# A selective scan with routed experts: register loads without a second range check, a table written between levels, three moved steps on TensorE

## The chip, the cores and the metric

The kernel runs on one core of a Trainium2 chip. The metric is the device time of one execution in microseconds. The engines are TensorE (PE in the profile, PEld for its weight loads), VectorE (DVE), ScalarE (ACT), GpSimd (POOL) and SyncE (SP), each with a queue of its own that it works off in order; they wait for each other through semaphores.

## What is computed

The input is x, 32 sequences of 512 tokens with 256 channels, 16384 tokens in all. The layer adds to x a state-space branch and a routed branch, both of the normalised x:

```python
xn = layernorm(x)
# branch 1, per sequence
x_in, z = split(xn @ W_in.T)                  # 512 channels each
xc = silu(causal_conv4(x_in) + conv_b)
B, C, dt = split(xc @ W_x.T)                  # 64, 64, 1;  dt = softplus(dt)
h = exp(A * dt) * h + xc * (B * dt)           # over time, 512 x 64 states
y = (h @ C + xc * D) * silu(z)
y1 = y @ W_out.T
# branch 2, per token: the one expert with the largest logit
logits = xn @ gate_w + gate_b
e = argmax(softmax(logits))
y2 = xn @ expert_w[e] + expert_b[e]
out = x + y1 + y2
```

## The kernel before

The work goes over 16 pairs of sequences (`NPAIR`), 1024 tokens each. The queues are written out by hand, engine by engine, and each engine's program is a chain of `step(n, do_ab, do_cd)`: step n does stages C and D of pair n (the scan and its output) and stages A and B of pair n + 1 (turning x, projections, convolution, B, C, dt and logits). So there is one step with A and B alone, 15 with both, and a last one, for pair 15, with C and D alone.

The scan is done in blocks of 128 tokens by levels. Level l = 0 to 6 doubles the length over which tokens see each other: TensorE makes the scores of a level (L476, tile `level`), VectorE multiplies the grown half of B and C in `cb` by a decay (`next_decay`, L958) and then copies the level's scores under a mask into `gm` (`mask_level`, L835). Scores of level l wait for the decay and the mask of level l - 1. On TensorE the levels are put between 16 units of projection (L414, tiles `yout` and `proj`, six matmuls each): `SCORES_AT` puts level l behind unit 2(l - 1), `TURN_AT` puts the four turns of the second sequence's xc (L465) behind units 1, 3, 5 and 7, `STATE_AT` the turned keys (L484) behind unit 12 and the three block states (L493) behind units 13, 14 and 15. Then come the products y (L510, L517), the logits (L437), and the token products (L428, tile `stage`) that give B, C and raw dt. ScalarE copies those out of PSUM (`bc`, `raw_dt`, L735 and L736); then TensorE turns C (L444, bc), turns the logits (L451), makes the first part of the output (L537), turns B times dt (L444, bdt, made by GpSimd at L1120) and A times dt (L444, dta), and makes the rest of the output. ScalarE empties the `stage` banks in the order in which TensorE fills them (`staged`, L633).

Routing gives each token a row in a buffer sorted by expert. GpSimd scatters the normalised tokens (`xs_dram`) and the sums of branch 1 (`rs_dram`) into it by indirect DMA. After the step before last, VectorE computes a table `tile_i` of three rows of 136 entries (`NT`): for each tile of 128 sorted rows its first row, and the offsets of its expert's weights and bias. It clamps each entry: the row by the dummy row, the expert number by 7. For each of the 8 experts it runs three small operations (L1070, L1071, L1073). Before and after that stand the counts of tiles and the writing of the three rows. Only behind the table does VectorE's last step begin.

The tile loop comes last: 17 turns of 8 tiles (`TILE_RING`). SyncE loads tile r from both buffers as soon as its last output has been sent, TensorE turns it (L607, L608), ScalarE copies it, TensorE multiplies it by its expert's weights (L624), VectorE adds bias and sum (L1102, L1105), and GpSimd scatters the result to the output (L1194). Expert and rows are known at run time only, so SyncE, TensorE and VectorE each load eight entries of the table into registers at the head of a turn (`of_tiles`, L286). With the loads come words that check each register against a range.

Of the kernel before, what the change touches and what calls it, by code (L numbers as in the profile page):

```python
# [7 lines left out]
P = 128  # L8
# [5 lines left out]
ALU = mybir.AluOpType  # L14
# [5 lines left out]
DM = 256  # L20
# [3 lines left out]
E = 8  # L24
KB = L // P
QB = 2 * KB
# [10 lines left out]
B_LOGIT, B_BC, B_CT, B_LGT, B_BT, B_DT, B_RANK = 0, 2, 5, 6, 7, 8, 9  # L37
# [4 lines left out]
TURN_AT = {1: 0, 3: 1, 5: 2, 7: 3}  # L42
STATES = KB - 1
STATE_AT = 12
# [80 lines left out]
def mamba_moe(nc, x, w_in, w_x, w_out, conv, a_row, gate_w, gate_b, ew, eb, mask, ident_d, upper_d,  # L125
# [13 lines left out]
    with ExitStack() as ctx:  # L139
# [223 lines left out]
        def _(pe):  # L363
# [178 lines left out]
            def step(n, do_ab, do_cd):  # L542
# [10 lines left out]
                for u in range(16):  # L553
# [76 lines left out]
        def _(act):  # L630
# [66 lines left out]
            def step(n, do_ab, do_cd):  # L697
# [8 lines left out]
                for u in range(16):  # L706
# [4 lines left out]
                    if do_cd and u == STATE_AT:  # L711
                        staged(n, C_BK, bkt[:, :], bank(n, C_BK)[:, 0:STATES * P])
                    if do_cd and u > STATE_AT:
                        state_copy(n, u - STATE_AT - 1)
# [64 lines left out]
        def _(dve):  # L779
# [192 lines left out]

            def step(n, do_ab, do_cd, do_ln):
# [19 lines left out]
                if do_cd:  # L993
                    open_y(n, 0), gate_y(n, 0), open_y(n, 1), gate_y(n, 1)
                    open_y(n, 2), open_y(n, 3), gate_y(n, 2), gated_low(n, 0)
                    gate_y(n, 3), gated_low(n, 1), gated_low(n, 2), gated_low(n, 3)
                    open_y(n, 4), gate_y(n, 4), open_y(n, 5), gate_y(n, 5)
                    gated_low(n, 4), open_y(n, 6), gate_y(n, 6), gated_low(n, 5)
                    open_y(n, 7), gate_y(n, 7), gated_low(n, 6)
# [46 lines left out]
            ch = Chain(dve, table_step, Pair(0, 0), 0)  # L1046
            ch.k = 3
            ones_row, cnt, ntf, end = tmp[0][:, 0:E], tmp[0][:, E:2 * E], tmp[0][:, 2 * E:3 * E], tmp[0][:, 3 * E:4 * E]
            dve.wait_ge(pos_ready, NPAIR)
            dve.wait_ge(yout_full, YOUT * (NPAIR - 1))  # L1050
            ch.did(dve.memset(zero[:, 0:DM], 0.0))
            ch.did(dve.memset(zero[:, DM:XS_W], float(NO_TOKEN)))
            ch.did(dve.memset(ones_row, 1.0))
            ch.did(dve.tensor_tensor(cnt, base[:, :], base0, ALU.subtract))
            ch.last()
            dve.tensor_tensor(pad_i[:, :], base[:, :], pad_row, ALU.add).then_inc(pads_ready, 1)
            ch.did(dve.tensor_scalar(cnt_i[:, :], cnt, float(P - 1), None, ALU.add))
            ch.last()
            ch.did(dve.tensor_scalar(cnt_i[:, :], cnt_i[:, :], 7, None, ALU.arith_shift_right))
            ch.last()  # L1060
# [180 lines left out]
```

## Time and profile before

| | before |
|---|---|
| median of 3 executions | 1568.05 us (1566.64 to 1572.24) |
| profiled execution | 1569.2 us, span 1567.4 us |
| busy of the span | PE 91%, PEld 77%, DVE 74%, ACT 43%, POOL 34% |
| mean granted TensorE clock | 0.946 |
| chain that ended last | PE 79%, issue 9%, DVE 5%, ACT 3%, POOL 2% |
| scatter to the output, landing | 3.4 us (136 of them) |
| load of a tile, landing | 3.0 us (xs), 3.1 us (rs) |

Times are those of one profiled execution unless they are called a median. The granted clock is a share of 2.4 GHz; a share of 0.5 is 1.2 GHz. The busy share of an engine is an average over stages, and the stages differ: the pair loop fills most of the first 1250 us, the last pair and the hand-over some 75 us, the tile loop the rest. "issue" in the chain is time in which an engine waits for nothing that the profile shows, such as sequencer words.

### The profile page before, as it was taken

Reading aid. Unit: us, or ns where it says so; the run is one execution under the profiler, and the core shown is the slowest. Engines: PE = TensorE matmul, PEld = TensorE weight load, DVE = VectorE, ACT = ScalarE, POOL = GpSimd, SP = SyncE. Lnnn points to the kernel's source line nnn. Section 1 sums busy time; section 2 is a strip of 40 time slices with the busy share of each in tenths; the row PEclk is TensorE's granted clock in tenths of the full one; section 3 lists DMA queues with packets and bytes.
Section 4 is the critical chain, followed back from the end, with each engine's and each line's share of the span. In section 5 each row is a group of like instructions: output and inputs, shape, how many; then the busy total and the mean of one; then the engine's idle time right before and its main releaser. Section 6 shows DMA issues by size and latency. Waiting matters only on the chain.

```text
span 1567.4 us, 31909 instructions
## 1 busy us (share of the span) xinstructions
PE 1429.4 (91%) x10112; PEld 1200.2 (77%) x10113; DVE 1154.0 (74%) x2497; ACT 675.0 (43%) x1372; POOL 530.0 (34%) x595
## 2 busy tenths in 40 slices
PE   5699999999999999999999999999999967777876
PEld 4679797879797979797879797979797846566664
DVE  6678787878787878787878787878787745555543
ACT  4454545454535453545454535454545411122221
POOL 0303232322322232223232323232323271665555
PEclk9799999999999999999999999999999959888888
DMA  4010202020302030203030302030302062777775
GB/s 142 17 38 15 95 15 95 19 91 8 102 12 98 8 102 13 98 4 106 9 102 8 102 11 100 5 105 7 102 8 75 12 211 68 233 225 226 226 223 168
DMA packets 97421, 129.49 MB, mean 83 GB/s; under 512 B 12864, under 2 KB 84035, under 8 KB 97156
## 3 DMA queue, kind: packets, MB, share of 16 engines
q1 hardware_dynamic: 77604, 74.85, 15.7%
q0 software_dynamic: 19680, 52.79, 9.3%
q8 instruction: 89, 1.46, 0.4%
q14 instruction: 48, 0.39, 0.1%
HBM read 74.83 MB, written 53.81 MB: 82 GB/s over the span
## 4 chain that ended last, share of the span: by engine, by line
PE 79%; issue 9%; DVE 5%; ACT 3%; POOL 2%; DMA 1%; SPq 1%; DVEq 0%; POOLq 0%; ACTq 0%
PE proj L414 12%; PE yout L537 11%; PE yout L414 11%; PE level L476 8%; PE stage L428 6%; PE yout L624 5%; PE stage L493 3%; PE stage L465 3%; PE yout L510 3%; PE level L624 3%; PE proj L510 3%; PE proj L394 2%; PE stage L437 2%; PE yout L517 1%; PE stage L444 1%
## 5 line engine op out<-in xcount | busy, mean ns | idle before, releaser
L814 DVE SCALAR_TENSOR_TENSOR xc<-proj,convs,xc 128x511 f32<-128x511 f32 (+2 forms) x192 | 143.3, 746 | 39.0 <-ACT xc L651 34.4
L1194 POOL DMA_INDIRECT out_x<-xc,pos x136 | 135.2, 994 | 100.6 <-DVE pos L1099 61.0
L1138 POOL DMA_INDIRECT xs_dram<-xn,pos x128 | 130.6, 1020 | 109.1 <-DVE pos L943 75.0
L537 PE MATMUL yout<-wout_hi,gy_hi 128*128 128x256 f32 x512 | 155.1, 303 | 8.1 <-DVE gy_lo L861 8.1
L476 PEld LDWEIGHTS level<-cb 64*128 64x128 f32 x1792 | 115.3, 197 | 60.0 <-issue 53.6
L476 PE MATMUL level<-cb 64*128 64x64 f32 x1792 | 130.9, 288 | 23.4 <-DVE gm L835 15.0
L814 DVE SCALAR_TENSOR_TENSOR xc<-yout,convs,xc 128x511 f32<-128x511 f32 (+2 forms) x192 | 143.1, 745 | 10.6 <-ACT xc L651 6.1
L537 PE MATMUL yout<-wout_hi,gy_lo 128*128 128x256 f32 x512 | 150.8, 295 | 0.0
L537 PE MATMUL yout<-wout_lo,gy_hi 128*128 128x256 f32 x512 | 150.6, 294 | 0.0
L958 DVE TENSOR_TENSOR cb<-cb,tots 128x512 f32<-128x512 f32 x112 | 77.8, 694 | 98.8 <-PE level L476 98.8
L1138 POOL DMA_INDIRECT rs_dram<-res,pos x128 | 125.1, 977 | 66.2 <-issue 37.8
L1113 POOL TENSOR_SCALAR var_eps<-mv 128x8 f32<-128x8 f32 x16 | 3.9, 241 | 423.3 <-DVE mv L788 423.3
L775 ACT ACTIVATE xc<-proj 128x256 f32<-128x256 f32 x136 | 50.6, 383 | 196.7 <-PE proj L608 195.6
L1120 POOL TENSOR_TENSOR bdt<-bc,sp 128x512 f32<-128x512 f32 x16 | 24.8, 1548 | 302.7 <-DVE sp L898 302.7
L428 PE MATMUL stage<-wx,xc 128*128 128x129 f32 x1024 | 120.2, 278 | 2.8 <-ACT lgt L633 2.8
L428 PEld LDWEIGHTS stage<-wx,xc 128*128 128x128 f32 x1024 | 117.2, 193 | 5.0 <-issue 3.2
L861 DVE TENSOR_TENSOR gy_lo<-gz,gy_hi 128x512 fp32r<-128x512 f32 x128 | 97.9, 786 | 26.9 <-ACT gy_hi L672 26.8
L414 PE MATMUL proj<-xt_hi,win_hi 128*128 128x512 f32 x256 | 111.3, 435 | 0.0
L414 PE MATMUL yout<-xt_hi,win_hi 128*128 128x512 f32 x256 | 111.3, 435 | 0.0
L537 PEld LDWEIGHTS yout<-wout_hi,gy_hi 128*128 128x128 f32 x512 | 103.6, 202 | 8.5 <-issue 8.2
L537 PEld LDWEIGHTS yout<-wout_hi,gy_lo 128*128 128x128 f32 x512 | 103.8, 203 | 0.0
L537 PEld LDWEIGHTS yout<-wout_lo,gy_hi 128*128 128x128 f32 x512 | 103.8, 203 | 0.0
(167 smaller groups left out, 3483.5 us busy)
## 6 DMA issues: line engine op xcount, KB each, us to landing
xn<-xs_dram SPq DMA_DIRECT2D x136, 128.5 KB, 3.0
xc<-rs_dram SPq DMA_DIRECT2D x136, 128.0 KB, 3.1
xn<-in_x SPq DMA_DIRECT2D x16, 1024.0 KB, 8.1
res<-in_x SPq DMA_DIRECT2D x16, 1024.0 KB, 5.8
out_x<-xc,pos POOLq DMA_INDIRECT x136, 3.4
xs_dram<-xn,pos POOLq DMA_INDIRECT x128
rs_dram<-res,pos POOLq DMA_INDIRECT x128, 2.4
xc<-in_ew SPq DMA_DIRECT2D x1, 2048.0 KB, 18.4
```

The lines of the kernel that those rows point to most:

```text
L414: ins = pe.matmul(ps[:, :], wi[:, k, w], xi[:, k, ab, :], start=(n == 0), stop=(n == 3 * KD - 1))
L428: ins = pe.matmul(ps[:, s * w:(s + 1) * w], blk(xc[m.par], ab, j)[:, c, :], wx[:, c, :], start=(c == 0), stop=(c == CD - 1))
L476: ins = pe.matmul(level_bank[ab][:, j * P:j * P + P // 2], left, right, start=True, stop=True)
L510: pe.matmul(unit_bank[v][:, j * P:(j + 1) * P], xct[:, ab, j, c * P:(c + 1) * P], gm[:, ab, j * P:(j + 1) * P], start=(j == 0), stop=False ...
L537: ins = pe.matmul(ps[:, s * DM:(s + 1) * DM], g[:, c, :], w[:, c, :], start=(k == 0), stop=(k == 3 * CD - 1))
L624: ins = pe.matmul(py[:, 0:DM], xt_t[r % 2][:, k * P:(k + 1) * P], ew_sb[:, bass.ds(col[r] + k * DM, DM)], start=(k == 0), stop=(k == KD - 1))
L775: act.activation(xt_t[r % 2], proj_bank[r % 2][:, 0:DM], ACT.Copy).then_inc(t_copied, 1)
L814: ins = dve.scalar_tensor_tensor(out_c[:, s:L], unit_bank[u % 4][:, 0:L - s], convs[:, c, DC - 1 - s:DC - s], out_c[:, s:L], ALU.mult, ALU ...
L861: dve.tensor_tensor(gy_lo[n.par][:, c, ab, :], g, gy_hi[n.par][:, c, ab, :].bitcast(F32), ALU.subtract).then_inc(gated, 1)
L958: dve.tensor_tensor(grown, grown, other, ALU.mult).then_inc(kq_ready, 1)
L1138: pool.indirect_dma_start(dst, bass.IndirectOffsetOnAxis(ap=pos[pair.par][:, q:q + 1], axis=0), rows_sb[:, q, :], None).then_inc(sent, 16)
L1194: pool.indirect_dma_start(out[:, :], bass.IndirectOffsetOnAxis(ap=tok_i[r], axis=0), rs_t[r], None, bounds_check=T - 1, oob_is_err=False). ...
```

## The change

Five edits, in the order of the diff:

1. The turns of xc go behind units 0, 2, 4 and 6, right behind the scores of levels 1 to 4. Block states 1 and 2 both go behind unit 14. ScalarE's copies move with them.
2. `of_tiles` tells the builder to leave out the run-time range check of the loaded registers.
3. TensorE turns the logits ahead of C, and ScalarE copies them ahead of C.
4. In the tile loop TensorE turns tile 0 of a turn ahead of its register load.
5. On VectorE the table is cut in pieces that stand between the levels of the last pair. `tiles_of_experts` (the clearing of rows, the counts and the row of pads), `ends_of_experts`, `count_expert` and `write_table` hold the same operations as before; `first_outputs` is the old text as a function.

```diff
--- before.py
+++ after.py
-TURN_AT = {1: 0, 3: 1, 5: 2, 7: 3}
+TURN_AT = {0: 0, 2: 1, 4: 2, 6: 3}
 STATES = KB - 1
-STATE_AT = 12
+KEYS_AT = 12
+STATES_AT = {13: (0,), 14: (1, 2)}
...
-            return nc.values_load_multi_w_load_instructions(tile_i[0:1, bass.ds(first, TILE_RING)], engines=[engine],
-                                                            min_val=0, max_val=most)[1]
+            return nc.values_load_multi_w_load_instructions(
+                tile_i[0:1, bass.ds(first, TILE_RING)], engines=[engine], min_val=0, max_val=most,
+                skip_runtime_bounds_check_because="VectorE clamps every entry of tile_i to its table's range")[1]
...
                     if do_cd and u in TURN_AT:
                         turn_xc(n, 1, TURN_AT[u])
-                    if do_cd and u == STATE_AT:
+                    if do_cd and u == KEYS_AT:
                         turn_keys(n)
-                    if do_cd and u > STATE_AT:
-                        block_state(n, u - STATE_AT - 1)
+                    if do_cd and u in STATES_AT:
+                        for j in STATES_AT[u]:
+                            block_state(n, j)
...
                 if do_ab:
+                    turn_logits(m)
                     after(pe, stage_copied, m.count(STAGE, B_BC + 3))
                     turn_states(m, B_CT, bc[:, 1, :, :])
-                    turn_logits(m)
...
             with pe.Fori(0, NT // TILE_RING) as i:
-                col = of_tiles(mybir.EngineType.PE, i * TILE_RING + NT, (E - 1) * KD * DM)
                 pe.wait_ge(xs_got[0], i * 16 + 16)
                 turn_tile(0)
+                col = of_tiles(mybir.EngineType.PE, i * TILE_RING + NT, (E - 1) * KD * DM)
...
+                    staged(m, B_LGT, lg[:, :, :], bank(m, B_LGT)[:, 0:QB * E].rearrange("p (q e) -> p q e", e=E))
                     after(act, yout_full, m.plus(-1).count(YOUT, 2 * CD))
                     staged(m, B_CT, cb[:, 0, :], bank(m, B_CT)[:, :])
-                    staged(m, B_LGT, lg[:, :, :], bank(m, B_LGT)[:, 0:QB * E].rearrange("p (q e) -> p q e", e=E))
...
+            def count_expert(ch, e):
                 ch.last()
                 ch.did(dve.scalar_tensor_tensor(e_j, tile_no, end[:, e:e + 1], e_j, ALU.is_ge, ALU.add))
                 ch.did(dve.tensor_scalar(t3, tile_no, end[:, e:e + 1], ntf[:, e:e + 1], ALU.is_ge, ALU.mult))
                 ch.last()
                 ch.did(dve.tensor_tensor(first, first, t3, ALU.add))
...
+            def last_step(n):
+                next_decay(n, 0)
+                mask_level(n, 0)
+                ch = tiles_of_experts()
+                for l in range(1, LEVELS):
+                    next_decay(n, l)
+                    mask_level(n, l)
+                    if l == 1:
+                        ends_of_experts(ch)
+                    elif l < LEVELS - 1:
+                        count_expert(ch, 2 * l - 4), count_expert(ch, 2 * l - 3)
+                write_table(ch)
+                carry_states(n)
+                first_outputs(n)
+                gated_low(n, 7)
+                for o in range(QB // 2):
+                    add_residual(n, o)
+
+            last_step(Pair(0, NPAIR - 1))
```

On TensorE, around the projection units 0 and 1 of a step with both halves, there stood before (`yout<-xt..` is unit 0 and 1 of the projection, `level` the scores of level 1, `stage<-ident,xc` a turn of xc, whose last three of four are not shown apart from the first):

```order
L414 MATMUL yout<-xt_hi,win_lo 128x512
L476 MATMUL level<-cb 128x64 [waits level_done,kq_ready]
L476 MATMUL level<-cb 128x64 x7
L414 MATMUL yout<-xt_hi,win_hi 128x512
L414 MATMUL yout<-xt_lo,win_hi 128x512
L414 MATMUL yout<-xt_hi,win_lo 128x512
L414 MATMUL yout<-xt_hi,win_hi 128x512
L414 MATMUL yout<-xt_lo,win_hi 128x512
L414 MATMUL yout<-xt_hi,win_lo 128x512
L465 MATMUL stage<-ident,xc 128x128 [waits stage_copied]
L465 MATMUL stage<-ident,xc 128x128 x3
```

And now:

```order
L416 MATMUL yout<-xt_hi,win_lo 128x512
L478 MATMUL level<-cb 128x64 [waits level_done,kq_ready]
L478 MATMUL level<-cb 128x64 x7
L467 MATMUL stage<-ident,xc 128x128 [waits stage_copied]
L467 MATMUL stage<-ident,xc 128x128 x3
L416 MATMUL yout<-xt_hi,win_hi 128x512
L416 MATMUL yout<-xt_lo,win_hi 128x512
```

The turn went ahead of the six matmuls of unit 1.

On TensorE, at the head of a turn of the tile loop, there stood before (`ISA` rows are sequencer words; the sixteen are eight register operations and eight assertions, and `proj<-ident,xn` is a half of a turned tile):

```order
L286 TENSOR_LOAD tile_i
L286 ISA x16
L612 ISA
L607 MATMUL proj<-ident,xn 128x128 [waits xs_got0]
L608 MATMUL proj<-ident,xn 128x128
L607 MATMUL proj<-ident,xn 128x128 [waits xs_got1]
L608 MATMUL proj<-ident,xn 128x128
```

And now:

```order
L610 MATMUL proj<-ident,xn 128x128 [waits xs_got0]
L611 MATMUL proj<-ident,xn 128x128
L287 ISA
L287 TENSOR_LOAD tile_i
L610 MATMUL proj<-ident,xn 128x128 [waits xs_got1]
L611 MATMUL proj<-ident,xn 128x128
```

The sixteen words are gone, here and on VectorE and SyncE, and tile 0 is turned ahead of the load.

On VectorE, behind the step before last, there stood before (`gz` holds the table's work rows, `cb` and `gm` are the level's; this is the end of the table and the first two levels):

```order
L1086 MEMSET signal 1x1 [waits table_step]
L958 TENSOR_TENSOR cb<-cb,tots 128x2x256 [waits level_full]
L835 COPY_PREDICATED gm<-masks,level 128x512 [waits large_ready,level_full,gm_cleared]
L958 TENSOR_TENSOR cb<-cb,tots 128x2x128x2 [waits tots_ready,level_full]
L835 COPY_PREDICATED gm<-masks,level 128x256x2 [waits large_ready,level_full,level_done]
```

And now, from the decay of level 2 of the last pair on:

```order
L962 TENSOR_TENSOR cb<-cb,tots 128x2x64x4 [waits tots_ready,level_full]
L839 COPY_PREDICATED gm<-masks,level 128x128x4 [waits large_ready,level_full,level_done]
L1083 SCALAR_TENSOR_TENSOR gz<-rows,gz 128x136 [waits table_step]
L1084 TENSOR_SCALAR gz<-rows,gz 128x136
L1086 TENSOR_TENSOR gz<-gz 128x136 [waits table_step]
L1083 SCALAR_TENSOR_TENSOR gz<-rows,gz 128x136 [waits table_step]
L1084 TENSOR_SCALAR gz<-rows,gz 128x136
L1086 TENSOR_TENSOR gz<-gz 128x136 [waits table_step]
L962 TENSOR_TENSOR cb<-cb,tots 128x2x32x8 [waits tots_ready,level_full]
```

Two experts are counted between a mask and the next decay, in four such places.

## Rows read from the trace of the kernel before

**Rows 1.** Stages: stretch, us, busy of PE, PEld, DVE, ACT, POOL, clock, DMA, GB/s.
```profile
170.00:1090.00 920.00, 897.39 (x6797) 760.16 (x6796) 747.53 (x1492) 450.90 (x897) 267.08 (x309) 0.98 0.16 54
...
1370.00:1540.00 170.00, 133.99 (x602) 106.87 (x601) 84.34 (x301) 36.85 (x100) 97.52 (x99) 0.87 0.72 226
```

**Rows 2.** Chain that ended last, one pair: start us, us, engine, tile, line.
```profile
1094.74 0.60 PE proj L394 x4
...
1098.14 0.87 PE proj L394 x8
...
1101.44 1.58 PE yout L414 x6
...
1103.46 1.39 PE proj L414 x6
...
1134.27 1.98 PE yout L510 x16
...
1141.64 1.78 PE yout L510 x16
```

**Rows 3.** The same chain, behind the token products.
```profile
1155.36 1.88 PE stage L451 x16
...
1157.23 4.57 PE yout L537 x24
...
1162.68 5.67 PE yout L537 x48
```

**Rows 4.** Timeline of PE: start us, us, operation, idle before and releaser; two pairs.
```profile
1083.94 0.65 PE L444 MATMUL stage<-ident,bdt 128*128 128x128 f32 x4 [0.39 <-POOL bdt L1120]
...
1154.70 0.66 PE L444 MATMUL stage<-ident,bc 128*128 128x128 f32 x4 [0.60 <-ACT raw_dt L736]
```

**Rows 5.** Timeline of DVE, table and first levels of the last pair.
```profile
1249.71 0.27 DVE L1051 MEMSET gz<- 128x256 f32 x1
...
1251.48 0.36 DVE L1070 SCALAR_TENSOR_TENSOR gz<-rows,gz 128x136 f32<-128x136 f32 x1
...
1259.83 0.30 DVE L1075 TENSOR_TENSOR gz<-rows,gz 128x136 f32<-128x136 f32 x1
...
1261.46 0.69 DVE L958 TENSOR_TENSOR cb<-cb,tots 128x512 f32<-128x512 f32 x1
...
1265.50 0.69 DVE L958 TENSOR_TENSOR cb<-cb,tots 128x512 f32<-128x512 f32 x1 [2.15 <-PE level L476]
```

**Rows 6.** Timeline of PE, the last pair.
```profile
1248.91 1.11 PE L476 MATMUL level<-cb 64*128 64x64 f32 x16
...
1263.49 1.97 PE L476 MATMUL level<-cb 64*128 64x64 f32 x16 [11.06 <-DVE gm L835]
...
1285.70 5.29 PE L493 MATMUL stage<-xct,bkt 128*64 128x512 f32 x12 [0.58 <-ACT bkt L633]
```

**Rows 7.** Timeline of PE around one turn's end in the tile loop.
```profile
1404.98 1.89 PE L624 MATMUL level<-xc 128*128 x8
...
1409.39 0.33 PE L607 MATMUL proj<-ident,xn 128*128 128x128 f32 x1 [2.52 <-issue]
...
1410.38 2.07 PE L624 MATMUL yout<-xc 128*128 x4 [0.34 <-ACT xc L775]
```

**Rows 8.** Line L286, words on PE's sequencer: ns min/median/max, first and last.
```profile
L286 PEldq FUSED_REGOPS  x136: 146/146/165, 1323.1 to 1547.0; - x136
```

**Rows 9.** Timeline of POOL, scatters of the tile loop, its first and last turns.
```profile
1332.93 1.23 POOL L1194 DMA_INDIRECT out_x<-xc,pos  x1 [5.54 <-DVE xc L1105]
...
1342.21 0.99 POOL L1194 DMA_INDIRECT out_x<-xc,pos  x1 [0.30 <-issue]
...
1344.26 0.98 POOL L1194 DMA_INDIRECT out_x<-xc,pos  x1 [1.06 <-DVE pos L1099]
...
1552.06 0.98 POOL L1194 DMA_INDIRECT out_x<-xc,pos  x1 [4.70 <-DVE pos L1099]
```

**Rows 10.** Timeline of DVE, a sum in the tile loop.
```profile
1405.03 0.42 DVE L1105 TENSOR_TENSOR xc<-yout,xc 128x256 f32<-128x256 f32 x1 [0.27 <-PE yout L624]
```

More of the change, by code:

```diff
@@ L36 @@
 STAGE = STAGE_B + STAGE_C
[L37 removed]
+B_LOGIT, B_BC, B_LGT, B_CT, B_BT, B_DT, B_RANK = 0, 2, 5, 6, 7, 8, 9
 C_TRA, C_TRB, C_BK, C_ST = 10, 14, 18, 19
@@ L710, in step @@
                         xct_copy(n, 1, TURN_AT[u])
-                    if do_cd and u == STATE_AT:
+                    if do_cd and u == KEYS_AT:
                         staged(n, C_BK, bkt[:, :], bank(n, C_BK)[:, 0:STATES * P])
-                    if do_cd and u > STATE_AT:
-                        state_copy(n, u - STATE_AT - 1)
+                    if do_cd and u in STATES_AT:
+                        for j in STATES_AT[u]:
+                            state_copy(n, j)
                 if do_ab:
@@ L1044, in _ @@
             step(Pair(0, NPAIR - 2), True, True, False)
[L1046 to L1060, printed above, removed]
-            ch.did(dve.tensor_copy(ntf, cnt_i[:, :]))
-            ch.last()
@@ L1063, in _, with tiles_of_experts @@
-            ch.did(dve.tensor_tensor_scan(end, ones_row, ntf, 0.0, ALU.mult, ALU.add))
-            ch.last()
-            e_j, first, t3 = tmp[1], tmp[2], tmp[3]
-            ch.did(dve.memset(e_j, 0.0))
-            ch.did(dve.memset(first, 0.0))
-            for e in range(E):
+            ones_row, cnt, ntf, end = (tmp[0][:, k * E:(k + 1) * E] for k in range(4))
+            e_j, first, t3 = tmp[1], tmp[2], tmp[3]
+            def tiles_of_experts():
+                ch = Chain(dve, table_step, Pair(0, 0), 0)
+                ch.k = 3
+                dve.wait_ge(pos_ready, NPAIR)
+                dve.wait_ge(yout_full, YOUT * (NPAIR - 1))
+                ch.did(dve.memset(zero[:, 0:DM], 0.0))
+                ch.did(dve.memset(zero[:, DM:XS_W], float(NO_TOKEN)))
+                ch.did(dve.memset(ones_row, 1.0))
+                ch.did(dve.memset(e_j, 0.0))
+                ch.did(dve.memset(first, 0.0))
+                ch.did(dve.tensor_tensor(cnt, base[:, :], base0, ALU.subtract))
+                ch.last()
+                dve.tensor_tensor(pad_i[:, :], base[:, :], pad_row, ALU.add).then_inc(pads_ready, 1)
+                ch.did(dve.tensor_scalar(cnt_i[:, :], cnt, float(P - 1), None, ALU.add))
+                return ch
@@ L1069, in _, with ends_of_experts @@
+            def ends_of_experts(ch):
+                ch.last()
+                ch.did(dve.tensor_scalar(cnt_i[:, :], cnt_i[:, :], 7, None, ALU.arith_shift_right))
+                ch.last()
+                ch.did(dve.tensor_copy(ntf, cnt_i[:, :]))
+                ch.last()
+                ch.did(dve.tensor_tensor_scan(end, ones_row, ntf, 0.0, ALU.mult, ALU.add))
+            def count_expert(ch, e):
                 ch.last()
@@ L1073, in _ @@
                 ch.did(dve.tensor_tensor(first, first, t3, ALU.add))
-            ch.last()
-            ch.did(dve.tensor_tensor(t3, tile_no, first, ALU.subtract))
-            ch.did(dve.tensor_scalar(tmp[4], e_j, float(CAP), None, ALU.mult))
-            ch.did(dve.tensor_scalar(tmp[5], e_j, float(E - 1), float(KD * DM), ALU.min, ALU.mult))
-            ch.did(dve.tensor_scalar(tmp[6], e_j, float(E - 1), float(DM), ALU.min, ALU.mult))
-            ch.last()
-            ch.did(dve.scalar_tensor_tensor(t3, t3, float(P), tmp[4], ALU.mult, ALU.add))
@@ L1081, in _, with write_table @@
-            ch.last()
-            ch.did(dve.tensor_scalar(tile_i[0:1, 0:NT], t3[0:1, :], float(DUMMY), None, ALU.min))
-            ch.did(dve.tensor_copy(tile_i[0:1, NT:2 * NT], tmp[5][0:1, :]))
-            ch.did(dve.tensor_copy(tile_i[0:1, 2 * NT:3 * NT], tmp[6][0:1, :]))
-            ch.last()
-            dve.memset(signal[:, 0:1], 0.0).then_inc(table_ready, 1)
-            step(Pair(0, NPAIR - 1), False, True, False)
+            def write_table(ch):
+                ch.last()
+                ch.did(dve.tensor_tensor(t3, tile_no, first, ALU.subtract))
+                ch.did(dve.tensor_scalar(tmp[4], e_j, float(CAP), None, ALU.mult))
+                ch.did(dve.tensor_scalar(tmp[5], e_j, float(E - 1), float(KD * DM), ALU.min, ALU.mult))
+                ch.did(dve.tensor_scalar(tmp[6], e_j, float(E - 1), float(DM), ALU.min, ALU.mult))
+                ch.last()
+                ch.did(dve.scalar_tensor_tensor(t3, t3, float(P), tmp[4], ALU.mult, ALU.add))
+                ch.last()
+                ch.did(dve.tensor_scalar(tile_i[0:1, 0:NT], t3[0:1, :], float(DUMMY), None, ALU.min))
+                ch.did(dve.tensor_copy(tile_i[0:1, NT:2 * NT], tmp[5][0:1, :]))
+                ch.did(dve.tensor_copy(tile_i[0:1, 2 * NT:3 * NT], tmp[6][0:1, :]))
+                ch.last()
+                dve.memset(signal[:, 0:1], 0.0).then_inc(table_ready, 1)
```

14 lines of the change are left out of this document (8 added, 6 removed).

## The prediction

> **What bounds the kernel now.** I read the busy time by stage first. From 170 to 1090 us, the loop over pairs, TensorE works 897.39 of 920.00 us; from 1370 to 1540, the loop over the sorted tiles, only 133.99 of 170.00, with the DMA engines at 0.72 [rows 1]. So the first stage pays for TensorE's own time and for little else, and the last one pays for waits. The chain of work that ended last, for one pair, shows what TensorE's pieces cost beside each other [rows 2, 3]. The timeline of VectorE and of TensorE in the last pair shows who holds whom there [rows 5, 6]. In the loop over tiles I read the timeline of TensorE around one turn of the loop, the rows of the line that loads the table into registers, and GpSimd's output scatters, which give the period [rows 7 to 9].
>
> **The loop over tiles: no second range check, first tile turned ahead of the load.** It has 17 turns of 8 tiles. GpSimd's first scatter of a turn stands at 1332.93, then 1344.26, and that of the last turn at 1552.06 [rows 9]: a first period of 11.33 us and then 15 periods of (1552.06 - 1344.26)/15 = 13.85. At a turn's end TensorE's last product begins at 1404.98 and lasts 1.89, so it ends at 1406.87; the first transpose of the next turn comes at 1409.39 after 2.52 us idle, the first product at 1410.38 [rows 7]. What lies between is the register load and eight pairs of a register operation of 146 ns and a short assertion (8 x 0.146 = 1.2 us at least, more with what each costs to start) [rows 8]; the order shows that just these sixteen words go. The load itself fits beside the last products, which are queued, so I count nearly the whole 2.52 as the sixteen words. Turned ahead of the load, tile 0 is also copied by ScalarE while the registers come. TensorE's gap of 1410.38 - 1406.87 = 3.51 us shrinks to the transposes, ScalarE's copy and the hand-over between them. Before, these and the transposes of tile 1 took 1410.38 - 1409.39 = 0.99; I take 0.8. By TensorE alone the period would fall by 2.7, to 11.1.
>
> Its clock may give more. The mean granted clock in this stage is 0.87 [rows 1], a mixture of 1.0 (2.4 GHz) and 0.5 (1.2 GHz), and the low part lies behind the gap: the first product of a turn, four matmuls, takes 2.07 where eight took 1.89 at the end of the turn before [rows 7]. After a gap of 0.8 it need not fall; then TensorE alone would need under 10 us.
>
> But two others stand close below. GpSimd issues a scatter in 0.99 us and is idle 0.30 before each [rows 9]: 8 x 1.29 = 10.3 us a turn. The DMA engines are busy 0.72 of 13.85 = 10.0 us a turn [rows 1]. And a tile buffer is a ring of eight: it is scattered, loaded again, turned, multiplied, added to, and scattered again, which is one period too. The first period, 11.33, went that way: tiles 0 to 7 were loaded from the start and SyncE had already read its registers, so no range check stood in its chain, though TensorE's clock was low in it. I take 11.3 for the other 15, since the loop's traffic makes landings longer (against) and the clock will be higher (for). Ends: 10.5 (GpSimd's pace and a little) and 12.3. Saving 15 x (13.85 - 11.3) = **38.3 us** (23 to 50). The words also go on VectorE and SyncE; there their time lies beside TensorE's and brings nothing of its own, but without it TensorE would wait for them: VectorE's are as long.
>
> **The last pair: the table between the levels.** Before, VectorE makes the whole table from 1249.71 to 1261.46 and only then touches level 0 of the last pair, though TensorE's scores for it were there at 1248.91 + 1.11 = 1250.02 [rows 5, 6]. TensorE has 11.06 us of idle time for it [rows 6]. Now VectorE takes level 0 at 1250.0: 11.4 us earlier. The table's pieces move into the gaps in which VectorE waits for scores, 2.15 us each [rows 5]. They fit: the start of the table up to the first expert is 1251.48 - 1249.71 = 1.8 us, spread over two gaps, and the eight experts take 1259.83 - 1251.48 = 8.35, so 2.09 for the two of a gap. The last part, 1261.46 - 1259.83 = 1.6 us, stands behind level 6, where TensorE makes block states for 5.29 us [rows 6] and VectorE has nothing to do. All behind it on VectorE, SyncE and GpSimd: the row of pads is ready some 2 us later, but GpSimd takes it after sixteen scatters that end later still; the tile loads wait for those pads, long before the last pair's output is there. So the last pair and everything after it move by **11.4 us**. Ends: 10.4 if each gap is overrun by the hand-over, 13 if TensorE's clock, at 1.2 GHz in this stretch before, stays high for the first levels, since there is no 11 us hole ahead of them (sixteen score matmuls take 1.97 behind the hole and 1.11 ahead of it [rows 6]).
>
> **The pair loop, 15 pairs.** (a) Logits ahead of C. The transposes of C wait 0.60 us for ScalarE's raw_dt in each pair [rows 4]; the turn of the logits, 1.88 us, needs nothing of that copy and now covers it. Next on TensorE are 24 matmuls of the output and then bdt, which GpSimd makes. In the pair shown the output part ran at half clock, 4.57 us where 48 such matmuls take 5.67 at full [rows 3], so bdt was ready and 0.60 is won. In a pair at full clock TensorE already waits 0.39 us for bdt [rows 4]: there the 0.60 turns into a longer wait and nothing is won. The chain of waits holds L451 in 9 of the 15 pairs (the row shown is one), so 9 x 0.60 = **5.4 us**. Ends 0 and 9, the upper if a shorter quiet stretch keeps the clock up in some of the nine; a fall costs 4.57 - 2.84 = 1.7 us.
>
> (b) Block states 1 and 2 together. After a block state the y products take 1.98, after other work 1.78 [rows 2]; the pair of blocks pays such a return once less: 15 x 0.20 = **3.0 us**. Ends 0 and 5. The cover: ScalarE's copies of states 1 and 2 now both stand ahead of the gate of unit 15, so the gate comes one copy later; y needs it only for the last of its four units, behind three quarters of products. Without that cover it would cost the one copy in each pair.
>
> (c) Turned x in a level's place. Six projection matmuls take 1.58 behind scores and 1.39 behind a turn [rows 2], so a turn put between them takes a switch of 0.19 from the projection. But the turn now pays for standing behind scores: in the pair's start four transposes behind scores take 0.60 where eight elsewhere take 0.87, so 0.44 for four: 0.16 more [rows 2]. Left are 0.03 to 0.04 for each of 60 turns: **2.4 us**. Ends 0 and 6. The stage banks do not make it wait: a turn needs the copy of two bank uses before, and that was made some microseconds earlier.
>
> **Sum.** 38.3 + 11.4 + 5.4 + 3.0 + 2.4 = 60.5 us. The profiled execution took 1569.2 us (span 1567.4), 1.15 above the median of 1568.05; 1569.2 - 60.5 = 1508.7, or **1507.5** beside the median.
>
> **Rivals.**
> - *The ring stretches.* With 10.0 us of DMA work in each turn of 11.3 the engines are 88% busy and landings grow; the period stops near 12.3 to 12.8. For it: DMA share 0.72 already [rows 1]. Against: the first period of 11.33 [rows 9]. Tail saving about 20, sum 42: 1526. Chance 0.20.
> - *Only GpSimd's pace is left.* Clock stays high, period 10.5, saving 50; sum 72: 1496. Chance 0.13.
> - *GpSimd is held by VectorE.* VectorE's sum has two inputs and takes 0.42 us [rows 10]; if each scatter had to wait for one, a turn would be 8 x (1.29 + 0.42) = 13.7 and the tail would save 2: sum 24, 1544. Against: the scatter at 1342.21 has just 0.30 ahead of it with such work around [rows 9]. Chance 0.03.
> - *The pair loop gives back.* If the new order makes the clock fall in all 15 pairs, 6 x 1.7 = 10 us are lost and (b), (c) bring nothing: sum 45, 1523. Chance 0.05.
> - *Slower.* A turn right behind the scores makes ScalarE copy it ahead of the next gate; should TensorE have to wait for that copy in the next unit, each of 60 turns would have to lose 1.0 us before the sum of 60.5 is gone: 1570 to 1575. The copy was made two units ahead of need, so I give it 0.02.
>
> [...]
>
> **How the numbers follow.** Forecast 0.57, own range 1500 to 1516 (periods of 10.9 to 11.8). The range of **1489 to 1531** takes in the GpSimd pace with every upper end of the pair loop, and the stretched ring; outside are the third and fifth rivals and the edges of the others. A change under 0.5% (7.8 us) is what I count as no change; all cases but the last are far beyond it: faster 0.97, same 0.01, slower 0.02.
>
> **What would show it.** Right: 15 periods of scatters of about 11.3 us; TensorE's idle time at a turn under 1 us and no sixteen words; in the last pair VectorE's level 0 right behind the last residual, gaps under 0.5 us, TensorE's hole of 11.06 gone; L444 of bc without a wait; bdt waited for in more pairs, at about 1 us. Wrong: periods near 13.7 with another releaser, SyncE waiting for scatters, landings over 4 us, or projection groups that stay at 1.58 with dearer turns.

## The result, and the profile of the changed kernel

The changed kernel took 1502.2 us (median of 4 runs, 1500.57 to 1504.6) where the kernel before took 1569.98 in the same series (median of 4, 1566.64 to 1572.24): a ratio of 0.9571, 95% interval 0.9546 to 0.9596. The forecast was 1507.5 with a range of 1489 to 1531. The profiled execution took 1501.55 us (span 1499.3), so 67.65 less than that of before. Where they went, read at three marks in both traces (the logits' turn of the last pair, the first output scatter, the first scatter of the last turn):

| stretch | before, us | after, us | saved | forecast |
|---|---|---|---|---|
| start to the logits' turn of the last pair | 1232.92 | 1209.42 | 23.5 | 10.8 |
| from there to the first output scatter | 100.01 | 87.35 | 12.7 | 11.4 |
| to the first scatter of the last turn | 219.13 | 187.93 | 31.2 | 38.3 |
| the end, and what lies around the span | 17.14 | 16.85 | 0.3 | - |

So the total is near the forecast partly by luck: the pair loop gave 12.7 us more than its share and the tile loop 7.1 less. Of the first stretch's 23.5 us, 2.4 lie ahead of the first turn of the logits (it stands at 57.39 before and at 54.96 after); in the traces of the other kernels below it stands anywhere from 55.1 to 59.8, so they are not the edits'. The stretches, in the columns of [rows 1]; the second now stands from 1310 to 1480:

```profile
170.00:1090.00 920.00, 890.53 (x6934) 761.25 (x6932) 762.37 (x1518) 464.42 (x920) 277.48 (x321) 1.00 0.17 56
1310.00:1480.00 170.00, 149.94 (x700) 106.69 (x699) 97.83 (x348) 44.48 (x116) 116.32 (x116) 0.99 0.85 265
```

TensorE's granted clock is 1.00 in the pair loop (0.98 before), and although TensorE is less busy there it does more instructions in the same 920 us. In the tile loop the clock went from 0.87 to 0.99 and the DMA engines from 0.72 busy to 0.85.

**Pair loop.** The timeline of TensorE behind the token products of one pair:

```profile
1057.14 1.95 PE L453 MATMUL stage<-both,lgt 40*128 40x8 f32 x16
1059.02 0.66 PE L446 MATMUL stage<-ident,bc 128*128 128x128 f32 x4
...
1063.83 0.65 PE L446 MATMUL stage<-ident,bdt 128*128 128x128 f32 x4 [1.31 <-POOL bdt L1151]
```

C (bc) has no wait where it had 0.60 us [rows 4] (0.60 to 0.68 over all pairs); bdt, which was waited for 0.38 to 0.61 us in six pairs and not at all in nine, is now waited for in every pair, 1.26 to 1.43 us. The chain that ended last shows one cycle of two projection units, to be laid beside [rows 2]:

```profile
1093.48 1.04 PE level L478 x16
1094.52 0.59 PE stage L467 x4
1095.11 1.39 PE proj L416 x6
1096.50 1.38 PE yout L416 x6
...
1110.31 1.87 PE stage L495 x8
1112.18 1.59 PE proj L416 x6
1113.77 1.78 PE yout L512 x16
```

**Last pair.** VectorE's levels 0 and 1, with the first piece of the table between them:

```profile
1226.89 0.69 DVE L962 TENSOR_TENSOR cb<-cb,tots 128x512 f32<-128x512 f32 x1 [0.36 <-PE level L478]
1227.50 1.30 DVE L839 COPY_PREDICATED gm<-masks,level 128x512 f32<-128x512 uint8 x1
1228.78 0.27 DVE L1062 MEMSET gz<- 128x256 f32 x1
...
1229.52 0.16 DVE L1070 TENSOR_SCALAR cnt_i<-gz 128x8 int32<-128x8 f32 x1
1230.35 0.69 DVE L962 TENSOR_TENSOR cb<-cb,tots 128x512 f32<-128x512 f32 x1 [0.66 <-PE level L478]
```

Level 0 stands right behind the last residual (which ended at 1226.53), and the pieces leave gaps of 0.23 to 0.82 us where there were 2.15 [rows 5]. From the logits' turn to level 0 it is 11.1 us less than before (17.47 for 28.54), and from level 0 to the first output scatter 1.6 less (69.88 for 71.47).

**Tile loop.** GpSimd's scatters, as in [rows 9]: the first of turns 1, 2 and 17.

```profile
1296.77 1.24 POOL L1225 DMA_INDIRECT out_x<-xc,pos  x1 [5.64 <-DVE xc L1136]
...
1307.34 0.98 POOL L1225 DMA_INDIRECT out_x<-xc,pos  x1 [0.30 <-issue]
...
1484.70 0.98 POOL L1225 DMA_INDIRECT out_x<-xc,pos  x1 [0.66 <-issue]
```

15 periods of (1484.70 - 1307.34)/15 = 11.82 us, where there were 13.85. TensorE around one turn's end, to be laid beside [rows 7]:

```profile
1418.99 1.89 PE L627 MATMUL level<-xc 128*128 x8
...
1421.26 0.33 PE L610 MATMUL proj<-ident,xn 128*128 128x128 f32 x1 [0.16 <-DMA xn<-xs_dram]
1421.43 0.27 PE L611 MATMUL proj<-ident,xn 128*128 128x128 f32 x1
1421.66 0.69 PE L627 MATMUL yout<-xc 128*128 x2
```

From the last product's end (1420.88) to the next product are 0.78 us, 3.51 in the turn shown of before. But a new wait stands inside the turns. The list of waits from 1320 to 1460 (engine, line, tile and releaser: us in total, times, longest) has TensorE's weight loads waiting for tiles, and the chain that ended last goes through two landings in each trip round the ring:

```profile
PEld proj L610 <- DMA xn<-xs_dram: 36.3, 61, 1.2
```

```profile
1396.06 3.65 DMA out_x<-xc,pos
...
1399.86 3.60 DMA xn<-xs_dram
1403.46 0.04 issue
1403.50 0.33 PE proj L610
...
1408.28 0.44 DVE xc L1136
...
1408.91 3.85 DMA out_x<-xc,pos
```

### The profile page after: what moved, and what is told of

The parts are those of the page before. It is cut to its first block, busy times and chain, and to the rows that moved or that the text cites. A ratio compares the mean times of both kernels' runs of the same rounds, so it can differ in the third digit from the quotient of the medians.

```text
span 1499.3 us, 31093 instructions
## 1 busy us (share of the span) xinstructions
PE 1386.7 (92%) x10112; PEld 1160.6 (77%) x10113; DVE 1154.1 (77%) x2497; ACT 681.7 (45%) x1372; POOL 530.0 (35%) x595
## 4 chain that ended last, share of the span: by engine, by line
PE 65%; issue 13%; DVE 8%; DMA 7%; ACT 3%; POOL 3%; DVEq 0%; POOLq 0%; SPq 0%; ACTq 0%
PE proj L416 12%; PE yout L416 11%; PE yout L539 9%; PE level L478 8%; PE stage L430 4%; PE stage L467 4%; DMA out_x<-xc,pos 3%; PE stage L495 3%; DMA xn<-xs_dram 3%; PE yout L512 2%; PE proj L512 2%; PE proj L396 2%; POOL bdt L1151 2%; PE yout L627 1%; DVE stats L787 1%
## 5 line engine op out<-in xcount | busy, mean ns | idle before, releaser
L539 PE MATMUL yout<-wout_hi,gy_hi 128*128 128x256 f32 x512 | 148.6, 290 | 8.1 <-DVE gy_lo L865 8.1
L539 PE MATMUL yout<-wout_hi,gy_lo 128*128 128x256 f32 x512 | 144.6, 282 | 0.0
L539 PE MATMUL yout<-wout_lo,gy_hi 128*128 128x256 f32 x512 | 144.3, 282 | 0.0
L1169 POOL DMA_INDIRECT rs_dram<-res,pos x128 | 124.0, 969 | 52.5 <-issue 37.8
L962 DVE TENSOR_TENSOR cb<-cb,tots 128x512 f32<-128x512 f32 x112 | 77.6, 693 | 83.6 <-PE level L478 80.5
L416 PE MATMUL proj<-xt_hi,win_hi 128*128 128x512 f32 x256 | 107.9, 422 | 0.0
L416 PE MATMUL yout<-xt_hi,win_hi 128*128 128x512 f32 x256 | 107.9, 421 | 0.0
L539 PEld LDWEIGHTS yout<-wout_hi,gy_hi 128*128 128x128 f32 x512 | 97.2, 190 | 8.9 <-issue 8.3
L416 PE MATMUL yout<-xt_hi,win_lo 128*128 128x512 f32 x256 | 101.4, 396 | 0.0
L416 PE MATMUL proj<-xt_hi,win_lo 128*128 128x512 f32 x256 | 100.8, 394 | 0.0
```

The lines of the kernel that those rows point to most:

```text
L416: ins = pe.matmul(ps[:, :], wi[:, k, w], xi[:, k, ab, :], start=(n == 0), stop=(n == 3 * KD - 1))
L539: ins = pe.matmul(ps[:, s * DM:(s + 1) * DM], g[:, c, :], w[:, c, :], start=(k == 0), stop=(k == 3 * CD - 1))
L962: dve.tensor_tensor(grown, grown, other, ALU.mult).then_inc(kq_ready, 1)
L1169: pool.indirect_dma_start(dst, bass.IndirectOffsetOnAxis(ap=pos[pair.par][:, q:q + 1], axis=0), rows_sb[:, q, :], None).then_inc(sent, 16)
```

## Experiments

Ratios are to the kernel before, run on the same chip in the same series, with a 95% interval. The changed kernel was not run again in these series, whose medians of the kernel before go from 1566.5 to 1569.9 us, so a difference to its 1502.2 is good to some 3 us. "Low stretches" are places from 90 us to 1240 us where the granted clock is 0.5 (1.2 GHz); each costs 1.7 us of full-clock work, and one of double length counts as two. The pair loop's body holds two pairs; at its end, the jump, TensorE's queue jumps back, five times in all, and stops for 1.5 us each time (7.5 in 5, before and in p_logits). How far pairs are apart is taken from one turn of the logits to the next.

**t_skip** and **t_turn**: the two halves of the tile loop's change, each alone on the kernel before.

```
 of_tiles:  return nc.values_load_multi_...(tile_i[...], ..., max_val=most,
+               skip_runtime_bounds_check_because=...)[1]
```

> The kernel before with the range check of the tile registers left out and nothing else. My theory: the sixteen words of a turn (eight register operations of 146 ns and eight assertions) are most of TensorE's 2.52 us stop, so the period falls from 13.85 to 11.7 to 12.0 us and 15 periods save 28 to 32 us: 1536 to 1540 us. A rival: the words run beside queued products and the late first transpose is what costs; then at most 10 us are saved, 1558 or more.

Measured 1537.23 us, 0.9803 (0.9781 to 0.9825); period (1521.97 - 1342.78)/15 = 11.95 us. As expected: 28.5 of the changed kernel's 30.5 us in these periods are the range check's. What is left lies within what traces differ by: with the changed tile loop the period is 11.82 in the changed kernel, 11.71 in a_logits_back and 11.99 in a_bdt_late.

```
+                pe.wait_ge(xs_got[0], i * 16 + 16)
+                turn_tile(0)
                 col = of_tiles(mybir.EngineType.PE, ...)
-                pe.wait_ge(xs_got[0], i * 16 + 16)
-                turn_tile(0)
```

> The kernel before with tile 0 turned ahead of TensorE's register read, the check kept. My theory: the words still stop the products, only the transposes and ScalarE's copy come off the gap of 3.51 us, 0.7 to 1.0 us a turn, 15 turns: 10 to 15 us saved, 1553 to 1558 us. A rival: VectorE's own sixteen words, which are as long, then hold TensorE in place of the turn and nothing measurable is saved, 1565 or more.

Measured 1567.95 us, 1.0004 (0.9988 to 1.0019); period 13.70. My theory fell: the time is the rival's, its reason only in part. The list of waits from 1360 to 1520 of this kernel, same columns as above:

```profile
DVE pos L1099 <- issue: 35.0, 11, 3.4
...
PE proj L607 <- issue: 30.1, 12, 3.0
...
PE proj L607 <- DMA xn<-xs_dram: 5.1, 5, 1.4
```

TensorE's stop is as long as before (30.1 and 32.1 us over 12 turns; it now stands ahead of tile 1's transposes, since the words still block the queue there), and so is VectorE's, 3.2 us a turn. No wait of TensorE for VectorE is in the list, as the rival had it; GpSimd's scatters wait for VectorE as long as before (40.3 and 42.3 us). What the earlier transposes give is met by a wait for loads that the kernel before does not have in this stretch. SyncE's own sixteen words stand ahead of a load, as the chain that ended last shows:

```profile
1414.90 0.53 SPq L286
...
1418.77 2.40 DMA xn<-xs_dram
1421.16 1.70 issue
1422.86 0.47 PE proj L607
```

Behind the landing at 1421.16 TensorE's own words still take 1.70 us. In t_skip VectorE's stop is 11.3 us in 14 turns, and the loads are waited for instead:

```profile
PE proj L608 <- DMA xn<-xs_dram: 14.8, 32, 1.4
...
DVE pos L1100 <- issue: 11.3, 14, 1.1
```

**t_table**: the table between the levels, alone on the kernel before (`last_step` in place of the table and the last `step`).

> The kernel before with the table of tiles made between the levels of the last pair and nothing else. My theory: level 0 starts 11.4 us earlier and all behind it follows: 11 to 13 us saved, 1555 to 1557 us, with the first output scatter of the tile loop earlier by as much. A rival: the tile loads, which wait for the table, start too late for it and the tile loop's head takes back half of it or more: 1561 us or more.

Measured 1553.58 us, 0.9926 (0.9898 to 0.9954), which is 11.6 us by the ratio and 12.9 by the medians; the first output scatter comes at 1320.03 instead of 1332.93. As expected.

**p_logits**: the logits ahead of C, alone on the kernel before; ScalarE's copies change places with them.

```
+                    turn_logits(m)
                     after(pe, stage_copied, m.count(STAGE, B_BC + 3))
                     turn_states(m, B_CT, bc[:, 1, :, :])
-                    turn_logits(m)
```

> The kernel before with the logits turned ahead of C and nothing else. After the result I hold that the pair loop gained some 16 to 20 us, more than the 10.8 forecast, because TensorE's granted clock no longer falls. Theory one: the reordered stretch alone does that. Then the low-clock stretches of the pair loop are gone in this kernel too, also those at the loop's jump, and it saves 12 to 18 us: 1550 to 1556. Theory two, that of the forecast: only a wait of 0.60 us is covered in nine pairs, the falls at the loop's jump stay, 5 to 7 us saved: 1561 to 1563. Theory three: the falls left because of the turned x and the merged states; then this one saves under 3 us.

Measured 1557.28 us, 0.9936 (0.9916 to 0.9955): 10 us, between the first two theories in time, and with the first in its mark: the low stretches are nearly gone.

| kernel | low stretches (lost full-clock us) | behind the logits | at the jump |
|---|---|---|---|
| before | 14 (24) | 9 | 5 |
| t_skip, t_turn, t_table | 15, 15, 14 (24 to 26) | 13, 12, 11 | 2, 3, 3 |
| p_turns, p_units | 12, 12 (20) | 9, 8 | 3, 4 |
| a_logits_back | 12 (20) | 8 | 4 |
| p_logits | 3 (5) | 2 | 1 |
| changed kernel | 1 (2) | 0 | 1 |
| a_xs_early, a_no_rs, a_out_apart (the changed kernel's pair loop) | 3, 4, 4 (5 to 7) | 1, 1, 1 | 2, 3, 3 |
| a_bdt_late, a_best | 3, 3 (5) | 0, 0 | 3, 3 |

Not in the table is the last pair, where the clock is low for 34 us from 1256.6 before and for 20.5 us from 1233.9 in the changed kernel. Behind the logits the order decides: 8 to 13 in the seven traces with C first, 0 to 2 in the seven with the logits first. At the jump it is 2 to 5 against 1 to 3, and the kernel before has the most of all, the changed kernel and p_logits the fewest: part of what the two main traces differ by there is the draw of one execution.

**p_units** and **p_turns**: the turned x in a level's place with and without the merged block states, on the kernel before; **a_logits_back**: the changed kernel with p_logits' edit undone.

```
-TURN_AT = {1: 0, 3: 1, 5: 2, 7: 3}
+TURN_AT = {0: 0, 2: 1, 4: 2, 6: 3}
-STATE_AT = 12
+KEYS_AT = 12
+STATES_AT = {13: (0,), 14: (1, 2)}     # p_units only
```

> The kernel before with the turned x in a level's place and block states 1 and 2 together, nothing else. The forecast had 5.4 us for the two; the changed kernel less the kernel with the logits alone turned ahead leaves 8.5 us over 14 pairs. Theory one: they are worth that by themselves, about 0.6 us a pair, and TensorE's low-clock stretches stay as many as before (13 to 15 in the pair loop): 1557 to 1561 us. Theory two: the two add up only once the low stretches are gone; then this kernel saves under 4 us, 1563 or more. Theory three: they take low stretches away as well, under 8 of them, and save over 12 us.

Measured 1558.05 us, 0.9941 (0.9917 to 0.9965), 9 us.

> The kernel before with the turned x in a level's place and nothing else (the block states stay apart). The two together saved about 9 us where 2.4 and 3.0 were forecast. Theory one: the turned x is the one that was sized too small; TensorE leaves fewer switches between kinds of work than the row of four transposes suggested, 0.10 us a turn or more: this kernel saves 5 to 7 us, 1560 to 1562. Theory two: the merged states were sized too small; then this one saves 2 to 3 us, 1564 to 1565.

Measured 1562.93 us, 0.9953 (0.9936 to 0.997), 7 us.

> The changed kernel with C turned ahead of the logits again, as before. Theory one (the order of these two is what kept the clock up): low-clock stretches are back behind the logits' turn, 10 or more in the pair loop, and it is 9 to 13 us slower than the changed kernel: 1511 to 1515 us. Theory two (several edits each keep the clock up): under 6 low stretches, 3 to 6 us slower, 1505 to 1508.

Measured 1511.53 us, 0.9634 (0.9606 to 0.9663), 9 to 10 above the changed kernel, with 12 low stretches. The first theory of p_units and of a_logits_back holds in time. p_turns lies between its two: it saves 7 us with an interval of 5 to 10, and its trace shows 0.07 us a turn where theory one had 0.10, beside two low stretches fewer. The traces split the two edits better. Pairs inside the loop, without a low stretch, are 77.1 us apart before, 76.8 with the turned x, 76.5 with both. So 0.3 us a pair each, 9 us together. The order of logits and C changes nothing in such pairs (77.1 before and in p_logits). It takes out the low stretches behind the logits. One there costs 0.7 us before (pairs 77.8 apart) and nothing in p_logits (77.1 with one and without), where it stands in place of the wait of 1.4 us for bdt. At the loop's jump it costs about 1.5: the five pairs of the kernel before that hold a jump are 78.3 us apart with no low stretch, 80.3, 80.6 and 80.5 with one at the jump and one behind the logits, and 81.5 with two at the jump; in p_logits they are 78.3 or 78.4 but for one of 80.2. The stretch at the jump in the pair of 81.5, in the columns of [rows 1], of the kernel before and then of the changed one:

```profile
307.00:314.00 7.00, 6.50 (x38) 6.01 (x39) 3.29 (x4) 2.50 (x5) 5.39 (x6) 0.55 0.29 101
```

```profile
302.00:309.00 7.00, 6.42 (x56) 5.51 (x56) 4.29 (x6) 4.13 (x8) 5.25 (x6) 1.00 0.32 109
```

38 matmuls at clock 0.55 against 56 at 1.00.

By the ratios the parts alone save 31 (t_skip), 0 (t_turn), 12 (t_table), 10 (p_logits) and 9 us (p_units), 61 together of the changed kernel's 67. No run assigns the other 6.

**a_xs_early**, **a_no_rs** and **a_out_apart**: what holds the tile loop at 11.8 us, all on the changed kernel.

```
-                    sp_eng.wait_ge(out_sent[r], i * 16 + 16)
-                    load_xs(row[r], r)
-                    load_rs(row[r], r)
+                    # r up to 12: tile r's rows once turned and their numbers copied
+                    sp_eng.wait_ge(t_turned, ...); sp_eng.wait_ge(t_tok, ...); load_xs(row[r], r)
+                    # the residual rows four tiles later
+                    sp_eng.wait_ge(out_sent[r - 4], ...); load_rs(row[r - 4], r - 4)
```

> The changed kernel with a tile's rows loaded again as soon as they are turned and their numbers copied, four tiles ahead of the residual rows, which still wait for the output scatter. Theory one: the period of 11.82 us is one trip round the ring, scatter landing 3.8 and load landing 3.55 in it; with the load out of the trip the next bound is GpSimd's 8 x 1.29 = 10.3, so the period is 10.4 to 10.9 and 14 to 21 us are saved against the changed kernel: 1481 to 1488. Theory two: the DMA engines, 0.85 busy, are the bound; landings grow by what is taken off the trip, the period stays over 11.4, under 6 us saved, 1496 or more.

Measured 1507.61 us, 0.9617 (0.9589 to 0.9646); period (1488.83 - 1309.98)/15 = 11.92. No faster than the changed kernel, against my first theory. But the chain that ended last does not point to the second either:

```profile
1379.06 4.08 DMA out_x<-xc,pos
...
1390.72 3.49 DMA xc<-rs_dram
...
1402.94 3.75 DMA out_x<-xc,pos
...
1414.03 3.56 DMA xc<-rs_dram
```

The residual rows are loaded into the buffer that the scatter reads, so the trip still has both landings, with rs in place of xs. The experiment had taken the wrong load out. It also had VectorE wait for a tile's residual rows before it copies the tile's numbers (the scatter before must be done with them), and the next load of xs waits for that copy, so even this load was not free of the trip.

```
                     sp_eng.wait_ge(out_sent[r], i * 16 + 16)
                     load_xs(row[r], r)
-                    load_rs(row[r], r)
```

This kernel leaves out the loads of the residual rows behind the first eight tiles, so its output is not the layer's.

> The changed kernel without the loads of the residual rows after the first eight tiles; later tiles add to what stands in the buffer, so the output is not the reference's. A third of the loop's DMA work is gone and the ring trip has the same members. If the traffic makes the landings long, they fall to 3.0 us or less each and the period to 10.3 to 10.8 (GpSimd's pace). If the landings are latency that traffic does not change, the period stays within 0.4 us of 11.8.

Measured 1487.62 us (2 runs), 0.9486 (0.9451 to 0.9522); period (1472.01 - 1311.62)/15 = 10.69. The DMA list from 1310 to 1470 has for each kernel the median from issue to landing, of the changed kernel and then of this one:

```profile
xn<-xs_dram SPq DMA_DIRECT2D x109, 128.5 KB, 3.3
```

```profile
xn<-xs_dram SPq DMA_DIRECT2D x119, 128.5 KB, 2.2
out_x<-xc,pos POOLq DMA_INDIRECT x121, 2.7
```

With the DMA engines 0.64 busy instead of 0.85 a load lands in 2.2 us instead of 3.3. The Trainium skill, DMA: Bandwidth & Descriptors, section "Latency and other measured facts", says that a DMA's fixed cost is mostly access latency to memory and shrinks with lighter load; the two rows agree in direction. They do not tell such a latency from the time that a load spends behind the loads that are gone.

```
-    dve.tensor_tensor(rs_t[r], prod[r % 4][:, 0:DM], rs_t[r], ALU.add).then_inc(t_sum, 1)
+    dve.tensor_tensor(out_t[r], prod[r % 4][:, 0:DM], rs_t[r], ALU.add).then_inc(t_sum, 1)
 SyncE, both loads of slot r:
-    sp_eng.wait_ge(out_sent[r], i * 16 + 16)
+    sp_eng.wait_ge(t_sum, i * TILE_RING + (r + 5))
```

VectorE waits for the scatter of a turn ago (from the second turn on), and the scatters read out_t.

> The changed kernel with the tile loop's sums written to eight buffers of their own, so that loads of a slot wait for TensorE and VectorE and no longer for the output scatter; no trip has more than one landing of each kind. Theory one: the trip with two landings (3.8 and 3.5 us) is what bound at 11.8; now GpSimd's 8 x 1.29 us and the DMA engines' 10.0 us of work are left: period 10.4 to 10.9, 14 to 21 us saved against the changed kernel, 1481 to 1488. Theory two: the DMA traffic itself is the bound; the period stays over 11.4, under 6 us saved.

Measured 1485.89 us, 0.9468 (0.9452 to 0.9483), 16 us under the changed kernel; period (1469.59 - 1312.54)/15 = 10.47. The stretch from 1310 to 1470:

```profile
1310.00:1470.00 160.00, 150.10 (x756) 116.65 (x754) 114.58 (x375) 48.02 (x125) 122.82 (x123) 1.00 0.94 302
```

All loads are back and the period is no longer than without a third of them, so it was not the DMA engines' throughput that bound at 11.82, but a trip with two landings in it, which are longer where there is more traffic (a_no_rs).

**a_bdt_late**: the changed kernel with 24 matmuls of the output ahead of bdt's turn; **a_best**: this and a_out_apart together.

```
+                if do_cd:
+                    product_out(n, 1)
                 if do_ab:
                     after(pe, bdt_ready, m.count(1, 1))
 ...
-                    product_out(n, 1), product_out(n, 2)
+                    product_out(n, 2)
```

> The changed kernel with the second part of the output product (24 matmuls, 2.84 us) ahead of the turn of bdt. Theory one: TensorE's wait of 1.3 to 1.4 us for GpSimd's bdt, which the changed kernel has in every pair, is covered, and what depends on the turned states has room: 15 x 1.0 to 1.35 = 15 to 20 us saved, 1482 to 1487. Theory two: the decays, which GpSimd makes from the states' turn, are needed at the next pair's start, so the stop there (1.46 us) grows by what is saved here: under 4 us, 1498 or more. Theory three: ScalarE turns to the tables and copies later and the clock falls again: slower.

Measured 1484.01 us, 0.9454 (0.9438 to 0.947), 18 us under the changed kernel. Pairs inside the loop are 74.8 us apart (76.5), and TensorE no longer waits for bdt.

> The changed kernel with both: the second part of the output product ahead of bdt's turn, and the tile loop's sums in buffers of their own. The two lie in different stages, so by my theory they add: 18 and 16 us off the changed kernel's 1502.2, 1466 to 1470 us, with the pair loop at some 75 us a pair and the tile loop at 10.6 to 10.9 us a turn. Rival: a faster pair loop leaves the last pair's scatters and the loads of the tiles closer together and the tile loop's head gives back some: 1471 to 1478.

Measured 1464.38 us (1461.75 to 1465.25), 0.9324 (0.9303 to 0.9346): 37.8 under the changed kernel by the medians (38.8 by the ratios), where the two alone give 34.5. So nothing of either is lost when they are together; the 3 to 4 us beyond their sum, and the 1.6 below the expected range, no run explains. Pairs are 74.8 us apart and turns take (1449.28 - 1291.50)/15 = 10.52.

## Why the prediction came out near, step by step

**Tile loop, 38.3 forecast, 31.2 measured.** The edits did what was said: the sixteen words are gone, TensorE's gap at the turn shown is 0.78 us for the 0.8 taken, and its clock stays up. Two steps missed. The period was taken at 11.3 from the first one [rows 9] and is 11.82: the first period takes 10.57 us now (11.33 before), near GpSimd's pace, on tiles that were loaded ahead; the later trips have a scatter's landing of 3.4 to 4.0 us and a load's of 3.2 to 4.0 in them. The rival "the ring stretches" named this mechanism and oversized it (12.3 to 12.8); a_no_rs and a_out_apart show it. Second, the forecast counted on tile 0's turn to take 3.51 to 0.8 together with the words; t_turn shows that by itself it is worth nothing, and together with the words no more shows than 15 x (11.95 - 11.82), 2 us, which is within the scatter of these periods. TensorE's shorter gap at the turn is spent again in waits for the tiles.

**Last pair, 11.4 forecast, 12.7 in the traces and 12 to 13 in t_table.** Right in mechanism and near in size: 11.1 us are level 0's earlier start. The other 1.6 come behind it, where two of the gaps (0.66 and 0.82 us) are over the 0.5 that was forecast, and the clock is low for 20.5 us instead of 34; the runs do not say how much of the 1.6 is the clock's.

**(a) Logits ahead of C, 5.4 forecast, 10 measured by p_logits (11.6 between its trace and that of before, over 14 pairs).** The cover of 0.60 us was right, and so was that a full-clock pair gains nothing, since bdt is waited for. The nine pairs that the chain gave are just the nine that have a low stretch behind the logits; at 0.7 us they are 6, near the 5.4. The upper end took 1.7 us for each fall that goes away; that is too much, since without the fall TensorE waits for bdt (1.26 to 1.43 us). The step that missed is a term held at nothing: the falls at the loop's jump. Five stood there before, at about 1.5 us each, 7.5 in all, and one is left in p_logits and in the changed kernel. How much of that the order earns stays open: the other kernels with C first have 2 to 4 there, the others with the logits first 2 or 3. Behind the logits the difference is clear: 8 to 13 against 0 to 2.

**(b) and (c), 3.0 and 2.4 forecast, 9 together measured.** For (c), a cycle before was 1.04 + 1.58 + 0.44 + 1.39 = 4.45 us, and is 1.04 + 0.59 + 1.39 + 1.38 = 4.40 by those four rows (4.39 from scores to scores, 4.46 before): 0.06 to 0.07 a turn where 0.03 to 0.04 was taken. Both sides of it came as read (the switch of 0.19, and the turn at 0.59 for 0.60); what is over are hundredths, and times 60 they make 4 us of 2.4. (b) counted one return too few: the merged states take 1.87 where they took 1.01 each, which the forecast had at nothing, beside the 0.20 of the y products that it had: 0.35 a pair, 5 us in 15.

**The rivals.** GpSimd held by VectorE: in a_out_apart eight scatters take 10.47 us, 1.31 each, beside all of VectorE's sums; 13.7 would have been needed. The Trainium skill, SBUF — State Buffer, section "SBUF: two separate sides", says that the port pair which VectorE shares with GpSimd is taken by a VectorE instruction in a two-port mode or with two inputs in SBUF. The rival's sum has one input in SBUF and the other in PSUM (yout or level), so by that section it takes no lock, and the 1.31 us agree. The pair loop giving back by clock falls: the reverse happened. Slower by ScalarE's copy of the turned x: TensorE's waits for that copy in the pair loop are at most 0.4 us each, and the pairs became shorter. One sum of the forecast is off: the GpSimd pace (50) with every upper end of the pair loop (9, 5 and 6) and the 11.4 saves 81.7 us, which is 1486 and lies just outside the range's 1489.

## What to carry to other kernels

Count a buffer's trip, landing by landing, before a loop's period is forecast: once other stops are gone, a buffer that is both scattered from and loaded into pays two landings per trip, and these grow with traffic. When a wait is covered by moved work, look at what is waited for next; here 24 more matmuls ahead of bdt were worth 18 us, where the wait that they covered, 1.3 us in 15 pairs, adds up to 20. Before an order is judged by its waits alone, list every place where the granted clock falls, at the loop's jump too, and in more than one trace: the count at the jump differs between executions whose pair loops are the same.

## What the runs showed of the chip

TensorE's clock did not fall where the waits were longest. Before, it fell behind the wait of 0.60 to 0.68 us for C in nine pairs, with the 16 small transposes of the logits behind it; in the changed kernel the wait for bdt of 1.3 us, with output matmuls on either side of it, is followed by no fall in the pair loop. Nor is a wait there needed: in p_logits the clock falls in two pairs some 3 us after the start of the logits' turn, and TensorE is busy without a gap from 520 us to the fall at 526.2. Whether the order of these two also keeps the clock up at the loop's jump, 15 us later, no run here settles; a_bdt_late, whose pairs have no wait for bdt, falls at three jumps.

A read of eight entries into registers stops VectorE for 3.2 us with its range check (35.0 in 11 turns) and for 0.8 without (11.3 in 14). Loads of 128 KB landed in 2.2 us at 193 GB/s and in 3.3 at 265 GB/s.
